# Transposing feed-forward activations by DMA, with a third gate/value bank pair and a new order on VectorE

### Which function is being tuned?

```python
def _act_quant(x):      # values become integers of -128..127, times 1/scale
    scale = QB / jnp.maximum(jnp.max(jnp.abs(x), axis=-1, keepdims=True), EPS)
    return jnp.clip(jnp.round(x * scale), -QB - 1, QB) / scale
...
x = x + tanh(g_xattn) * (attention(layernorm(x), ctx) @ Wo.T + bo)
y = layernorm(x)
h = y * rsqrt(mean(y * y) + EPS) * w_norm
value, gate = split(act_quant(h) @ weight_quant(w_gv).T)      # 512 -> 2 x 2048
u = value * silu(gate)
x = x + tanh(g_ffn) * (y + act_quant(u) @ weight_quant(w_out).T)   # 2048 -> 512
```

### What was edited?

`hq` and `uq` are turned by transposing DMAs that SyncE issues, one of 128 KB for `hT` and two of 256 KB for `uT` in each tile; the transposes on TensorE and ScalarE's copies out of PSUM are gone. `hT` and `uT` have two buffers. The PSUM banks that the transposes used make a third pair of gate and value banks, and `sg` has a third part. The last step of quantising `h`, which writes `hq`, moves from VectorE to ScalarE, behind the four SiLUs. VectorE starts each iteration with the normalisation and finishes the output of tile i-3 behind it; TensorE runs the attention projection, the output product, and then all gate and value products. The output weights are loaded behind the first `hT` instead of behind the gate and value weights. The loop is unrolled in full, and small filler instructions (`carried`, `pool_carried`) are gone.

```diff
-        hT = sb("hT", [P, KC, P], BF16)
+        hT = sb("hT", [P, 2, KC, P], BF16)
...
-        sg = sb("sg", [P, 2, 512])
+        sg = sb("sg", [P, 3, 512])
         u, uround, uq = sb("u", [P, HID]), sb("uround", [P, HID]), sb("uq", [P, HID], BF16)
-        uT = sb("uT", [P, HC, P], BF16)
+        uT = sb("uT", [P, 2, HC, P], BF16)
...
-        UT, WO, OUT, QT = 0, 1, 6, 7
-        GV = ((2, 3), (4, 5))
+        WO, OUT = 0, 1
+        GV = ((2, 3), (4, 5), (6, 7))
...
         def iterations(eng, emit):
 
-            loop_to = UN + (NTILE - UN) // UN * UN
-            for i in range(UN):
-                emit(i, i)
-            with eng.Fori(1, loop_to // UN) as k:
-                for m in range(UN):
-                    emit(k * UN + m, m)
-            for i in range(loop_to, NTILE + 3):
+            for i in range(NTILE + 3):
                 emit(i, i % UN)
...
+
+        def turned(i, m, lag, parts):
+
+            return (i - m) * 8 * parts + ((m - lag) // 2 + 1) * 16 * parts
...
-                sp.dma_start(woutT[:], wout_dram).then_inc(wout_ld, 16)
                 for p in range(2):
                     sp.wait_ge(attn_st[p], 16 * a["x"].shape[0] // 2)
...
                         load_tile(sp, i + 1, (m + 1) % 2)
+                    if active(i, 1):
+                        sp.wait_ge(hq_ok, i)
+                        if not (isinstance(i, int) and i < 3):
+                            sp.wait_ge(gv_mm, (i - 2) * JB)
+                        sp.dma_start(hT[:, (m - 1) % 2], hq[:], transpose=True).then_inc(hT_ld[(m - 1) % 2], 16)
+                        if i == 1:
+                            sp.dma_start(woutT[:], wout_dram).then_inc(wout_ld, 16)
+                    if active(i, 2):
+                        for w in range(2):
+                            sp.wait_ge(uq_ok, (i - 2) * 2 + w + 1)
+                            if w == 0 and not (isinstance(i, int) and i < 4):
+                                sp.wait_ge(out_mm, i - 3)
+                            sp.dma_start(uT[:, m % 2, 8 * w:8 * w + 8, :], uq[:, w * HID // 2:(w + 1) * HID // 2], transpose=True
+                                         ).then_inc(uT_ld[m % 2], 16)
                     if active(i, 3):
                         t = i - 3
                         sp.wait_ge(o_ok, t + 1)
...
-                pool.memset(ones[:], 1.0).then_inc(const_ok, 1)
-                pool.memset(pool_carried[:], 0.0).then_inc(const_ok, 1)
-                pool.wait_ge(const_ok, 2)
...
-                        pool.tensor_tensor(pool_carried[:, 0:1], pool_carried[:, 1:2], minus_half[:, 0:1], ALU.mult)
                         for w in range(2):
                             half = slice(w * HID // 2, (w + 1) * HID // 2)
                             pool.tensor_scalar(uround[:, half], u[:, half], us[:, 3:4], ROUND, ALU.mult, ALU.add
...
-                    if active(i, 1):
-                        act.wait_ge(h_t, i)
-                        nc.scalar.activation(hT[:], bf(QT)[:, 0:KC * P].rearrange("p (c t) -> p c t", c=KC), ACT.Copy
-                                             ).then_inc(hT_ok, 1)
                     if active(i, 2):
                         t = i - 2
                         for w in range(2):
                             half = slice(w * HID // 2, (w + 1) * HID // 2)
                             act.wait_ge(uround_ok, 2 * t + w + 1)
                             if not (isinstance(i, int) and i == 2):
-                                act.wait_ge(u_t, 2 * t)
+                                act.wait_ge(uT_ld[(m - 1) % 2], turned(i, m, 3, 2))
                             nc.scalar.activation(uq[:, half], uround[:, half], ACT.Copy, bias=-ROUND).then_inc(uq_ok, 1)
...
                     def silu(j):
                         t = i - 1
-                        act.wait_ge(gv_mm, t * JB + j + 1)
+                        n = t * JB + j
+                        act.wait_ge(gv_mm, n + 1)
                         if j == 0:
                             act.wait_ge(c1_ok, t + 1)
-                        if not (isinstance(i, int) and i == 1 and j < 2):
-                            act.wait_ge(u_ok, t * JB + j - 1)
-                        nc.scalar.activation(sg[:, j % 2, :], bank[GV[j % 2][1]][:], ACT.Silu,
+                        if n >= 3:
+                            act.wait_ge(u_ok, n - 2)
+                        nc.scalar.activation(sg[:, n % 3, :], bank[GV[n % 3][1]][:], ACT.Silu,
                                              scale=c1[:, (m - 1) % UN:(m - 1) % UN + 1]).then_inc(sg_ok, 1)
...
-                    def uT_half(w):
-                        t = i - 2
-                        if w == 0 and not (isinstance(i, int) and i == 2):
-                            act.wait_ge(out_mm, t)
-                        act.wait_ge(u_t, 2 * t + w + 1)
-                        nc.scalar.activation(uT[:, 8 * w:8 * w + 8, :], bf((QT, UT)[w]).rearrange("p (c t) -> p c t", c=8),
-                                             ACT.Copy).then_inc(uT_ok, 1)
-
-                    if active(i, 2):
-                        uT_half(0)
                     if active(i, 1):
                         silu(2)
-                    if active(i, 2):
-                        uT_half(1)
-                    if active(i, 1):
                         silu(3)
+                    if active(i, 0):
+                        act.wait_ge(ln, (i + 1) * LN_STEPS)
+                        if not (isinstance(i, int) and i == 0):
+                            act.wait_ge(hT_ld[(m - 1) % 2], turned(i, m, 1, 1))
+                        nc.scalar.activation(hq[:], hround[:], ACT.Copy, bias=-ROUND).then_inc(hq_ok, 1)
...
-                        nc.vector.scalar_tensor_tensor(u[:, cols], bank[GV[j % 2][0]][:], c1[:, (m - 1) % UN:(m - 1) % UN + 1],
-                                                       sg[:, j % 2, :], ALU.mult, ALU.mult).then_inc(u_ok, 1)
+                        nc.vector.scalar_tensor_tensor(u[:, cols], bank[GV[(t * JB + j) % 3][0]][:], c1[:, (m - 1) % UN:(m - 1) % UN + 1],
+                                                       sg[:, (t * JB + j) % 3, :], ALU.mult, ALU.mult).then_inc(u_ok, 1)
...
-                    if active(i, 3):
-                        t = i - 3
-                        dve.wait_ge(out_mm, t + 1)
-
-                        if active(i, 0):
-                            dve.wait_ge(xb_ok, i + 1)
-                        else:
-                            dve.wait_ge(out_st, (t - 1) * 16)
-                        nc.vector.scalar_tensor_tensor(o_sb[:, (m - 3) % 2, :], bank[OUT][:], c2[:, (m - 3) % UN:(m - 3) % UN + 1],
-                                                       base[:, (m - 3) % UN, :], ALU.mult, ALU.add).then_inc(o_ok, 1)
                     if active(i, 0):
                         dve.wait_ge(wo_mm, i + 1)
                         dve.wait_ge(xb_ok, i + 1)
 
                         link(nc.vector.scalar_tensor_tensor(x1[:], bank[WO][:], gates[:, 2:3], xb[:], ALU.mult, ALU.add))
                         link(nc.vector.bn_stats(bn[:], x1[:]))
-                        carrier()
                         link(nc.vector.bn_aggr(mv[:], bn[:]))
                         link(nc.vector.tensor_scalar(rs[:, 0, 0:1], mv[:, 1:2], EPS, None, ALU.add), False)
                         dve.wait_ge(pow_ok, 2 * i + 1)
                         link(nc.vector.tensor_scalar(y[:], x1[:], mv[:, 0:1], rs[:, 0, 1:2], ALU.subtract, ALU.mult), False)
+                    if active(i, 3):
+                        t = i - 3
+                        dve.wait_ge(out_mm, t + 1)
+                        if t >= 2:
+                            dve.wait_ge(out_st, (t - 1) * 16)
+                        nc.vector.scalar_tensor_tensor(o_sb[:, (m - 3) % 2, :], bank[OUT][:], c2[:, (m - 3) % UN:(m - 3) % UN + 1],
+                                                       base[:, (m - 3) % UN, :], ALU.mult, ALU.add).then_inc(o_ok, 1)
                     if active(i, 1):
                         products(0)
...
-                        link(nc.vector.tensor_scalar(hround[:], h[:], hs[:, 3:4], ROUND, ALU.mult, ALU.add))
-                        if not (isinstance(i, int) and i == 0):
-                            dve.wait_ge(h_t, i)
-                        link(nc.vector.tensor_scalar(hq[:], hround[:], ROUND, None, ALU.subtract), False)
+                        link(nc.vector.tensor_scalar(hround[:], h[:], hs[:, 3:4], ROUND, ALU.mult, ALU.add), False)
                     if active(i, 1):
                         t = i - 1
                         products(3)
...
-                    if active(i, 3):
-
-                        t = i - 3
-                        pe.wait_ge(uT_ok, 2 * t + 2)
-                        if isinstance(i, int) and i == 3:
-                            pe.wait_ge(wout_ld, 16)
-                        if not (isinstance(i, int) and i == 3):
-                            pe.wait_ge(o_ok, t)
-                        for k in range(HC):
```

(91 more changed lines are left out.)

### Where does the old version spend its time?

The page is one execution under the profiler, slowest core; times in us unless marked ns, Lnnn a source line. Parts: engine busy times, 40 slices in busy tenths (PEclk is TensorE's granted clock), DMA queues, the critical chain, the costliest instruction groups (busy, mean ns, idle before and its releaser), DMA issues. The chain is left out here.

```text
span 1396.9 us, 31556 instructions
## 1 busy us (share of the span) xinstructions
PE 1331.6 (95%) x13233; PEld 1027.8 (74%) x13271; DVE 832.5 (60%) x1521; ACT 561.6 (40%) x929; POOL 184.5 (13%) x229
## 2 busy tenths in 40 slices
PE   6999999799999999999999999999579999999997
PEld 5888888688888888888888888888435555555553
DVE  5157435444763653574456366445478888888884
ACT  3334343333333333333333333333145655556563
POOL 0000000000000000000000000000134444544441
PEclk9999999899999999999999999999779999999998
DMA  5233323321112222112131212211531111111110
GB/s 167 84 111 116 103 71 100 109 75 51 51 51 74 72 81 74 52 51 81 52 93 52 74 52 71 80 30 30 160 131 50 65 45 56 56 53 60 45 38 23
DMA packets 89860, 101.02 MB, mean 72 GB/s; under 512 B 30672, under 2 KB 55792, under 8 KB 89616
## 3 DMA queue, kind: packets, MB, share of 16 engines
q1 hardware_dynamic: 89456, 98.77, 23.2%
q10 hardware_dynamic: 288, 0.52, 0.2%
HBM read 79.87 MB, written 19.40 MB: 71 GB/s over the span
## 5 line engine op out<-in xcount | busy, mean ns | idle before, releaser
L670 DVE TENSOR_SCALAR kmap<-m_banks,mask_cur 128x512 f32<-128x512 f32 (+1 forms) x192 | 135.3, 746 | 369.9 <-PE m_banks L865 369.9
L1313 PE MATMUL fbank<-wgvT,hT 128*128 128x512 bf16 x775 | 182.9, 383 | 3.9 <-ACT hT L1119 1.8
L723 PE MATMUL m_banks<-ctxT_hi,wkT_hi 128*128 128x362 f32 x512 | 173.5, 339 | 2.7 <-DVE woT_lo L574 1.4
L724 PE MATMUL m_banks<-ctxT_lo,wkT_hi 128*128 128x362 f32 x512 | 168.9, 330 | 0.0
L725 PE MATMUL m_banks<-ctxT_hi,wkT_lo 128*128 128x362 f32 x512 | 168.4, 329 | 0.0
L723 PE MATMUL m_banks<-wvT_hi,ctxT_hi 128*128 128x512 f32 (+1 forms) x384 | 156.3, 407 | 1.5 <-DVE kmap L670 1.0
L724 PE MATMUL m_banks<-wvT_lo,ctxT_hi 128*128 128x512 f32 (+1 forms) x384 | 152.1, 396 | 0.0
L725 PE MATMUL m_banks<-wvT_hi,ctxT_lo 128*128 128x512 f32 (+1 forms) x384 | 152.0, 396 | 0.0
L1313 PEld LDWEIGHTS fbank<-wgvT,hT 128*128 128x128 bf16 x800 | 73.9, 99 | 98.7 <-DVE u L1184 10.9
L518 ACT ACTIVATE kT<-m_banks,bias_col 128x361 f32<-128x361 f32 x128 | 71.8, 562 | 180.9 <-PE m_banks L725 180.9
L865 PE MATMUL m_banks<-fmap_k,kT 32*128 32x64 f32 (+1 forms) x3072 | 103.3, 270 | 12.2 <-DVE kmap L670 3.9
(11 more groups left out here) (140 smaller groups left out, 2137.8 us busy)
## 6 DMA issues: line engine op xcount, KB each, us to landing
ctx_nat<-in_ctx SPq DMA_DIRECT2D x32, 512.0 KB, 5.3
w_stage<-in_L_ffn_w_gv SPq DMA_DIRECT2D x32, 512.0 KB, 4.4
w_stage<-in_L_ffn_w_out SPq DMA_DIRECT2D x16, 512.0 KB, 5.2
ctx_nat<-in_ctx SPq DMA_DIRECT2D x32, 210.0 KB, 5.7
x_nat<-in_x SPq DMA_DIRECT2D x8, 800.0 KB
attn_scratch<-attn_sb SPq DMA_DIRECT2D x32, 200.0 KB, 3.1
w_stage<-attn_scratch SPq DMA_DIRECT2D x25, 256.0 KB, 2.9
w_stage<-in_x SPq DMA_DIRECT2D x25, 256.0 KB, 3.0
```

The lines of the kernel that those rows point to most:

```text
L670: nc.vector.tensor_scalar(kmap[0:n, j, half * 512:(half + 1) * 512].rearrange("p (k f) -> p k f", k=2), m_banks[0:n, 2 * half:2 * half + 2 ...
L723: nc.tensor.matmul(out_, lh, rh, start=(k == 0), stop=False)
L724: nc.tensor.matmul(out_, lh, rl, start=False, stop=False)
L1313: last = nc.tensor.matmul(bank[GV[j % 2][w]][:], hT[:, c, :], wgvT[:, c, w * HID + j * 512:w * HID + (j + 1) * 512], start=(c == 0), stop= ...
```

### How long did it take before?

| what | us |
|---|---|
| median of 3 runs | 1398.28 (1395.72 to 1401.01) |
| the profiled execution's own time | 1398.58 |
| its span in the profile | 1396.9 |
| TensorE matmuls busy in the span | 1331.6 (95%) |
| VectorE busy | 832.5 (60%) |
| ScalarE busy | 561.6 (40%) |
| GpSimd busy | 184.5 (13%) |
| the feed-forward half, from the start of its weight load at 998.22 us | 398.7 |
| of 50 us from 1150: TensorE, VectorE, ScalarE, GpSimd busy | 49.74, 43.77, 27.63, 23.29 |

### Faster or slower?

Faster: a run takes 1.0% less time than it did.

The changed kernel takes 1384.90 us (median of 5, 1381.25 to 1386.35) where the kernel before takes 1398.28 (5 runs beside it, 1395.72 to 1401.19). The ratio is 0.990, with a 95% interval of 0.9879 to 0.992: about 1% faster. The forecast was 1408 us and slower. The profiled execution took 1384.95 us, its span 1383.2.

The account below looks back on a forecast made before the run. The loop through the transfer was to bound a tile at 14.7 us, 0.2 longer: 5 us over some 23 periods, plus 5 for filling and draining, 1398 + 10 = 1408 us; 8 times in 10 between 1380 and 1445.

Parts of the forecast that it names:

- Two engines at their bound: Feed-forward tile: TensorE fills 14.50 us, VectorE nearly; relieved of 1.4 and 0.49 us, VectorE alone would set 13.6 to 14.0.
- The loop through the transfer: Feed-forward, one `hround` to the next through ScalarE, transfer, eight matmuls and SiLU: 10.97 us plus transfer, a 14.7 us period.
- The 0.3 us for handing over: Estimated time for handing over between engines in the new feed-forward loop, 0.3 us of its 10.97.
- The transfer: Transposing transfer of 128 KB for `hT`, with issue, signals and turning: estimated at 3.7 us.
- The way to the other side: Transfer takes 2.8 us or less, VectorE's 13.8 us sets the period, kernel ends at 1387 us; no separate chance given.
- The edges: Filling and draining, where transfers replace short transposes with nothing to hide them: 5 us added.
- The output weights: Their later load stays hidden, as they are first needed two tiles later; no time added.

### Why was the prediction wrong: the transfer was put too long, and the edges too dear?

The forecast was 1408 us and slower; the kernel took 1384.9 us, 13.4 us faster than the 1398.28 before. The main cause is that a tile takes 13.81 us instead of 14.50: TensorE was rid of its transposes and VectorE of one pass, and the transfer in their place came soon enough, in 2.47 us, to set no bound of its own.

**Two engines at their bound: right, and it is the main cause.** The forecast said that TensorE fills the 14.50 us of a tile, that VectorE is nearly as full, and that without the transposes VectorE would set a period (the time from one tile to the next) of 13.6 to 14.0 us. It is 13.81 us, and 20 tiles at 0.69 us less are 13.8 us, all that the span gave up. Both reliefs were needed. With `hq` written by VectorE again a tile takes 14.29 us and the kernel 1395.4; with 20 transposes per tile put back on TensorE, on constants, 14.30 us and 1394.2, with TensorE busy all the time. Either alone gives back most of the gain, because the two engines stand within half a microsecond of each other. The third pair of gate and value banks gave nothing: with two pairs the kernel took 1384.86 us. Two readings were a little off. The forecast counted TensorE's transposes at 1.4 us, by busy times whose ends overlap what follows; from start to start they take 1.1. And the 13.81 us are not VectorE's work alone: it is busy for 12.28 and waits 0.95 for GpSimd's power, which starts 0.36 us after its input is ready because GpSimd is still rounding `u`, a pass of 2.21 us; in the kernel before it started 0.09 us after its input, and the wait was 0.67.

**The loop through the transfer: right in kind and in size.** The forecast put the way from one `hround` by ScalarE, transfer, products and SiLU to the next at 10.97 us plus the transfer. With the transfer made 3.79 us long by issuing it twice, the period was 14.71, so the rest is 10.92 us. The 0.3 us for handing over, which the forecast took from no row, comes out at about 0.25 by this.

**The transfer: this step failed.** The forecast estimated it at 3.7 us, from one row of a plain transfer that lands 2.0 us after its issue, and added 1.7 us for issue, signals and the turning, which no row showed. It took 2.47 us from the end of `hq` to the first product; the profile gives 2.4 us from issue to landing, issue included. With 2.47 the loop is 13.4 us and lies 0.4 us under VectorE's 13.8; with 3.7 it lies 0.9 above. So 1.2 us in one term turned the sign: the kernel with the doubled transfer took 1410.6 us, near the 1408 forecast. The way to the other side was named and priced (a transfer of 2.8 us or less, 13.8 us a tile, 1387 us), and that is what happened.

**The edges: wrong by 5 us, through the same term.** The forecast charged 5 us for transfers in filling and draining, a charge that no row showed. The changed kernel starts its third tile 0.7 us ahead, and its drain is 0.7 us longer: nothing in sum. With the transfer doubled, filling and draining took 7.2 us longer than in the kernel before (58.7 us instead of 54.1 from the start of the weight load to the third tile, 57.1 instead of 54.5 from tile 22 to the end). So at 3.7 us the charge would not have been too dear; it hung on the same wrong term.

**The output weights: hidden, as forecast, but their place counts.** The forecast said that their load is hidden because they are needed late. In the place that the change gave it, it is. The forecast left out what stands behind the load in its queue: with the load ahead of the first `hT`, that transfer took 6.24 us instead of 2.58 and the kernel 1388.3 us.

What stays open: no run undid the new order on VectorE or TensorE, the unrolled loop, the fillers that went or ScalarE's copies by themselves, so what each of them is worth is not shown. VectorE's busy time fell by 0.56 us a tile, of which `hq` is 0.43 and a filler copy most of the rest. Nor is it shown whether VectorE's 0.95 us wait for GpSimd's power could be shortened or filled with profit. The one run that tried moved `uq` as well, made VectorE wait 1.03 us for ScalarE, and took 1426.7 us; none put the power ahead of the rounding of `u` on GpSimd.

### What carries over to other kernels?

Where two engines are within some per cent of each other, work taken from one pays only down to the other's row, so price the change as the smaller of the two, and expect that undoing either half gives most of the gain back. A transfer put in the place of transposes takes no time of TensorE, but it adds latency to the loop that feeds it: sum that loop, compare it with the busiest engine's row, and give the transfer's length a range rather than a point where no row shows one, because the sign can hang on it. Before moving work into a wait, check what its engine does next for the engine that waits; and where an engine waits for another, look at what that other one does first.

### What did the runs show of the hardware?

- A transposing transfer of 128x512 bf16 values within SBUF occupied the issuing queue for 1.20 us and landed 2.4 us after its issue began; one of 128x1024 took 1.23 to 1.80 us (median 1.30) and landed after 2.8 (median; at most 4.0), against 0.57 and 2.3 for a plain store of 256 KB in the same run. When two of 128x512 were issued back to back, the second landed 2.5 us after its own issue began, so about one issue behind the first. The page counts 156,272 DMA packets instead of 89,860, with 16.5 MB more: about 250 bytes for each packet added.
- The Trainium skill, Advanced Engine Details and Errata, X-Bar Transpose (TRN2), says that such transfers are as fast as regular ones. At these sizes the trace agrees only roughly: 2.8 us to landing against 2.3, and 1.30 us of the issuing queue against 0.57.
- GpSimd's addition (`xb`) and VectorE's `h`, both of 128x512 f32, overlap in time, and the one that starts second is the slower for it. When `h` started first it took 0.90 us and the addition 1.75; when the addition started first, it took 1.29 us and `h` 1.78.
